# Dispatch to the experts, shared expert and weight splitting moved into the steps of the tanh recurrence

### What does this kernel compute?

```python
def _L1_cond2_ref(x, h0, Wx, Wh, b):
    xW = jnp.einsum('ntd,dh->nth', x, Wx) + b
    def step(h_prev, xw_t):
        h_next = jnp.tanh(xw_t + h_prev @ Wh)
        return (h_next, h_next)
    ...
def _L1_ffn_ref(x, gate_w, gate_b, shared_wg, shared_wu, shared_wd, experts_wg, experts_wu, experts_wd):
    router_logits = jax.nn.sigmoid(x @ gate_w + gate_b)
    expert_values, expert_indices = jax.lax.top_k(router_logits, k=TOP_K)
    expert_values = expert_values / jnp.sum(expert_values, axis=-1, keepdims=True)
    ...
    return x + _mlp(x, shared_wg, shared_wu, shared_wd) + expert_weighted
...
x = x + _L1_ffn_ref(_L1_cond2_ref(x, cond_1024, ...), ...)
```

### What does the change do?

`rnn_stage` and the first block of `moe_stage` become `rnn_dispatch_stage`. Token tiles are now the 16 newest steps of all 8 sequences (128 tokens) instead of 128 tokens of one sequence. While half h+1 is stepped, each engine does after each step cs the piece `tile_work(cs, ...)` for the tile of half h: logits, rows, shared expert, top two, counts, addresses, two row scatters. Per tile TensorE does 6 fp32 matmuls, 12 fp16 ones of 128 columns, 3 of 256 columns and 2 small ones. One expert's weights are split in every two halves. The last tile's work comes after the last step, and after it the table of tiles is made. `expert_stage` takes the 64 full tiles first and then one partial tile per expert; the padding rows are scattered at its start instead of ahead of it, and the output is stored in pieces of 16 steps. The core of the diff:

```diff
+            def tile_work(cs,tile,sp):
+                if cs==0:
+                    pe.wait_ge(h_fp32,tile*C+C)
+                    nc.tensor.matmul(pl[:,0:NE],h_tile(0,sp),gw[:,0],start=True,stop=False)
+                if cs==1: nc.tensor.matmul(pl[:,0:NE],h_tile(1,sp),gw[:,1],start=False,stop=True).then_inc(logits,1)
+                if cs==2:
+                    pe.wait_ge(kept,tile+1)
+                    turn_row(0,sp)
+                if cs==3: turn_row(1,sp).then_inc(row_turned,1)
+                if 4<=cs<8:
+                    if cs==4: pe.wait_ge(hs_lo,tile+1)
+                    for m in range(3*(cs-4),3*(cs-3)): last=upward(m,sp)
+                    if cs==7: last.then_inc(up_done,1)
+                if cs==9:
...
+                if cs==10:
+                    pe.wait_ge(x_copied,tile+1)
+                    residual(0)
+                if cs==11: residual(1)
+                if cs==13:
+                    pe.wait_ge(hid_lo,tile+1)
+                    downward(0); downward(1)
+                if cs==14: downward(2).then_inc(acc_done,1)
...
+                    for cs in range(C):
+                        step(half,cs,st)
+                        project_next(half,cs,st)
+                        tile_work(cs,it*2+q,1-st)
+            for cs in range(C):
+                step(NHALF-1,cs,1)
+                tile_work(cs,NT-2,0)
+            for cs in range(C): tile_work(cs,NT-1,1)
...
+                    for cs in range(C):
+                        step(half,cs,st)
+                        tile_work(cs,tile,1-st)
+                        if q==0 and cs in (6,9,13):
+                            if cs==6: act.wait_ge(w_loaded[0],it*48+96)
+                            high_weights(0,it,(6,9,13).index(cs))
...
+                if cs==7:
+                    after()
+                    done(nc.vector.tensor_scalar(gate[:,sp],top[:,0:2],tot[:,0:1],None,ALU.mult))
+                    for c in range(2): done(nc.vector.tensor_scalar(oh[:,c],expert[:,:],topf[:,c:c+1],None,ALU.is_equal))
+                    after()
+                    nc.vector.tensor_tensor(picked[:,:],oh[:,0],oh[:,1],ALU.add).then_inc(chosen,1)
...
+                if cs==15:
+                    dve.wait_ge(acc_done,tile+1)
+                    to=base[:,tile] if isinstance(tile,int) else base[:,bass.ds(tile,1)].rearrange("p a d -> p (a d)")
+                    done(nc.vector.tensor_copy(acc[:,:],pa)); after()
+                    assert n[0]==PER,n
+                    nc.vector.tensor_tensor(to,acc[:,:],pr[:,0:D],ALU.add).then_inc(kept,1)
...
+                if g==NF: sp.wait_ge(pads_sent,16*NE)
...
+            for e in range(NE):
+                nc.gpsimd.indirect_dma_start(rows_dram[:,:],bass.IndirectOffsetOnAxis(pad_row[:,e:e+1],0),pad[:,e,:],None).then_inc(pads_sent,16)
```

More of the change, by code:

```diff
@@ L1456, in _, with expert_weights, rnn_dispatch_stage @@
                     nc.scalar.activation(rs[:,j],ps_n[:,j,:],ACT.Sqrt,scale=1.0/D,bias=eps[:,0:1]).then_inc(rooted,1)
-def rnn_stage(nc, XT, HT, Wx, Wh, bias, h0T, T=T):
+def expert_weights(wall,part,x,w,k):
+    at={"gate":0,"up":2*I,"down":4*I}[w]+k*I
+    n=D if w=="down" else I
+    return wall[:,part,x,at:at+n] if isinstance(x,int) else wall[:,part,bass.ds(x,1),at:at+n].rearrange("p a n -> p (a n)")
+def rnn_dispatch_stage(nc, XT, HT, Wx, Wh, bias, h0T, gate_w, gate_b, swg, swu, swd, ewg, ewu, ewd, ident, wall, tile_row, group_experts, pad, pad_row, rows_dram):
     with ExitStack() as ctx:
@@ L1480, in _ @@
             sp.dma_start(b[0:1,:],bias.rearrange("(a n) -> a n",a=1)).then_inc(loaded,16)
+            load_expert(0,swg,swu,swd)
+            load_expert(1,ewg[NE-1],ewu[NE-1],ewd[NE-1])
+            sp.dma_start(gw[:,:,:],gate_w.rearrange("(k p) n -> p k n",p=P)).then_inc(gate_loaded,16)
+            sp.wait_ge(init,5)
+            sp.dma_start(gb[0:1,:],gate_b.rearrange("(a n) -> a n",a=1)).then_inc(gate_loaded,16)
+            sp.wait_ge(pads_made,1)
+            sp.dma_start(rows_dram[NE*REGION:NE*REGION+NE*P,:].rearrange("(t p) w -> p t w",p=P),pad[:,:,:]).then_inc(spare_sent,16)
+            with loop(nc,sp,NL) as it:
+                sp.wait_ge(w_lo,3*it+6)
+                one=[w[bass.ds(it,1)].rearrange("e a c -> (e a) c") for w in (ewg,ewu,ewd)]
+                load_expert(0,*one)
         @block.gpsimd
@@ L1485, in _, with stage @@
             nc.gpsimd.memset(zeros[:,:,:],0.0).then_inc(zeroed,1)
+            nc.gpsimd.memset(ones_f[:,:],1.0).then_inc(init,1)
+            nc.gpsimd.memset(all_ones[:,:],1.0).then_inc(init,1)
+            nc.gpsimd.memset(gb[:,:],0.0).then_inc(init,1)
             pool.wait_ge(zeroed,1)
-            pool.sem_inc(hist_saved,4)
-            def stage(st,half,before=0):
+            def stage(st,half,done):
                 n=0
@@ L1500, in _ @@
             stage(1,C//2,4)
[L1501 to L1507, removed]
+            nc.gpsimd.memset(before[:,:],1.0).then_inc(zeroed,1)
@@ new lines, in _, with scatter, scatters @@
+            nc.gpsimd.iota(row_i[:,:],pattern=[[P,2]],base=JUNK,channel_multiplier=1).then_inc(init,1)
+            def scatter(buf,c):
+                nc.gpsimd.indirect_dma_start(rows_dram[:,:],bass.IndirectOffsetOnAxis(row_of[:,buf,c:c+1],0),xrow[:,buf,:],None).then_inc(sent[c],16)
+            def scatters(tile,buf):
+                pool.wait_ge(tagged[1],tile+1)
+                pool.sem_inc(pool_passed,1)
+                scatter(1-buf,1)
+                pool.wait_ge(row_lo,tile+1)
+                pool.wait_ge(tagged[0],tile+1)
+                pool.sem_inc(pool_passed,1)
+                scatter(buf,0)
@@ new lines, in _ @@
+            pool.wait_ge(x_projected,1)
+            stage(0,C,8)
+            pool.wait_ge(first_rows,1)
+            for c in range(2): scatter(1,c)
+            for c in range(2): pool.wait_ge(sent[c],16)
+            with loop(nc,pool,NL) as it:
+                for q in range(2):
+                    pool.wait_ge(x_projected,it*2+q+2)
+                    stage(1-q,(it*C+q*(C//2)+3*(C//2))%(T//2),it*8+4*q+12)
+                    scatters(it*2+q,q)
+            scatters(NT-2,0)
+            scatters(NT-1,1)
@@ L1508, in _ @@
+            pool.wait_ge(tagged[1],NT+1)
+            scatter(1,1)
+            for c in range(2): pool.wait_ge(sent[c],16*(NT+1+c))
         @block.tensor
@@ new lines, in downward, with residual @@
+            def downward(n):
+                wpart,xpart=((0,0),(1,0),(0,1))[n]
+                return nc.tensor.matmul(pa,hid[:,xpart],expert_weights(wall,wpart,NE,"down",0),start=False,stop=(n==2),skip_group_check=True)
+            def residual(k): return nc.tensor.matmul(pa[:,k*P:(k+1)*P],xc[:,k],ident[:,:],start=(k==0),stop=False,skip_group_check=True)
+            def tile_work(cs,tile,sp):
[12 more added lines that the diff above has]
+                if cs==9:
+                    pe.wait_ge(chosen,tile+1)
+                    nc.tensor.matmul(pc[:,0:NE],before[:,:],picked[:,:],start=True,stop=True,skip_group_check=True)
+                    nc.tensor.matmul(pc[:,NE:2*NE],all_ones[:,:],picked[:,:],start=True,stop=True,skip_group_check=True).then_inc(counts,1)
+                    pe.wait_ge(row_lo,tile+1)
+                if cs==10:
[6 more added lines that the diff above has]
+                if cs==14: downward(2).then_inc(acc_done,1)
@@ new lines, in step @@
+            def step(half,cs,st,first=False):
+                par=cs%2; j=cs//2
+                for hpart,ready,wparts in ((0,hi_ready,(0,1)),(1,h_ready,(0,))):
+                    if not (first and cs==0): pe.wait_ge(ready, half*C+cs)
+                    for k in range(2):
+                        for u in range(2):
+                            for wpart in wparts:
+                                last=nc.tensor.matmul(pre(st,par)[:,u,j], whp[:,wpart,k,u*P:u*P+P], hp[:,k,hpart], start=False,stop=True,skip_group_check=True)
+                last.then_inc(pre_ready,1)
@@ L1516, in _, with project_next @@
+            def project_next(half,cs,st):
+                if cs<14:
+                    if cs==0: pe.wait_ge(x_staged, half*4+8)
+                    for n in range(2*cs,2*cs+2): last=project(1-st,n)
+                    if cs==13: last.then_inc(x_projected,1)
             pe.wait_ge(init,2); pe.wait_ge(wsplit,7); pe.wait_ge(h0split,4); pe.wait_ge(x_staged,4)
@@ L1518, in _ @@
             last.then_inc(x_projected,1)
[L1519 to L1532, removed]
+            for cs in range(C):
+                step(0,cs,0,first=True)
+                project_next(0,cs,0)
@@ new lines, in _ @@
+            pe.wait_ge(gate_loaded,32); pe.wait_ge(init,14)
+            nc.tensor.matmul(pl[:,0:NE],ones_f[:,:],gb[:,:],start=True,stop=True).then_inc(bias_made,1)
+            pe.wait_ge(w_hi,3); pe.wait_ge(w_lo,3); pe.wait_ge(bias_kept,1)
+            with loop(nc,pe,NL) as it:
+                for q in range(2):
+                    half,st=it*2+q+1,1-q
+                    for cs in range(C):
```

(250 more changed lines are left out.)

555 lines of the change are left out of this document (106 added, 449 removed).

### What did one profiled run look like?

One profiled execution on the slowest core, in us unless ns is written; L12 is line 12 of the kernel. 1 busy time (PEld: TensorE's weight loads), 2 busy tenths in 40 slices (PEclk: granted clock), 3 DMA queues, 4 the chain that ended last, 5 costly groups with the idle time before them and its releaser, 6 DMA issues. The chain is left out here.

```text
span 4292.8 us, 139659 instructions
## 1 busy us (share of the span) xinstructions
PE 3397.7 (79%) x56816; PEld 2438.4 (57%) x56816; DVE 2231.9 (52%) x6192; ACT 1538.2 (36%) x4958; POOL 1192.6 (28%) x1597
## 2 busy tenths in 40 slices
PE   6666638888888888299897499999999978885673
PEld 4443327777777777155542266666666656663562
DVE  4449744444444444388413578877777822225333
ACT  1112213333333333177302355555555523333231
POOL 0002260000010000133100355555555533333442
PEclk9789965555555555599778799999999955557897
DMA  3001000000000000310100100000000000003335
GB/s 118 0 29 39 20 20 3 3 3 3 3 3 3 3 3 3 85 23 22 35 0 0 45 2 2 2 2 2 2 2 2 2 6 0 0 0 94 116 114 174
DMA packets 105854, 106.57 MB, mean 25 GB/s; under 512 B 51627, under 2 KB 93044, under 8 KB 104761
## 3 DMA queue, kind: packets, MB, share of 16 engines
q1 hardware_dynamic: 97720, 78.68, 6.2%
q0 software_dynamic: 7680, 21.06, 1.4%
HBM read 71.10 MB, written 28.60 MB: 23 GB/s over the span
## 5 line engine op out<-in xcount | busy, mean ns | idle before, releaser
L638 PE MATMUL banks<-hp,whp 128*128 128x8 f16 x24576 | 741.6, 168 | 152.8 <-DVE hp L695 152.8
L638 PEld LDWEIGHTS banks<-hp,whp 128*128 128x128 f16 x24576 | 697.5, 104 | 234.1 <-DVE hp L695 233.3
L1527 PE MATMUL rnn_banks<-rnn_hp,rnn_whp 128*128 128x8 f16 x6144 | 286.5, 171 | 86.2 <-ACT rnn_hp L1539 21.3
L1527 PEld LDWEIGHTS rnn_banks<-rnn_hp,rnn_whp 128*128 128x128 f16 x6144 | 240.2, 106 | 165.2 <-ACT rnn_hp L1539 160.9
L661 ACT ACTIVATE ig<-banks 128x32 f32<-128x32 f32 x512 | 100.9, 197 | 610.1 <-PE banks L638 610.1
L1015 ACT ACTIVATE att_PH<-att_stp 128x1024 f16<-128x1024 f32 (+3 forms) x258 | 183.2, 710 | 374.3 <-PE att_stp L833 374.3
L690 DVE SCALAR_TENSOR_TENSOR carry<-ig 128x16 f32<-128x16 f32 x512 | 92.9, 182 | 426.8 <-ACT ig L661 426.8
L616 POOL COPY HT<-hist 128x128 f32 x64 | 21.2, 407 | 986.3 <-DVE hp L700 986.3
L1562 DVE TENSOR_TENSOR rnn_hp<-rnn_hist,rnn_hp 128x16 f16<-128x16 f32 x512 | 94.5, 185 | 337.0 <-ACT rnn_hist L1541 337.0
L1080 POOL TENSOR_TENSOR att_QK<-att_rot,att_QK 128x512 f16<-128x512 f32 x133 | 174.4, 1311 | 337.1 <-ACT att_QK L1007 337.1
L624 PE MATMUL banks<-xs,wxp 128*128 128x64 f16 x3168 | 264.3, 241 | 0.0
(11 more groups left out here) (552 smaller groups left out, 7464.4 us busy)
## 6 DMA issues: line engine op xcount, KB each, us to landing
exp_xt<-expert_rows_scratch SPq DMA_DIRECT2D x80, 129.0 KB, 2.1
edge_cb<-cols_scratch SPq DMA_DIRECT2D x16, 512.0 KB, 3.5
exp_found<-expert_found_scratch SPq DMA_DIRECT2D x16, 512.0 KB, 6.0
gen_w<-in_L_cond_W_dram SPq DMA_DIRECT2D x2, 3072.0 KB
mod_xn<-in_x_dram SPq DMA_DIRECT2D x8, 512.0 KB
XT<-in_xT_dram SPq DMA_DIRECT2D x1, 4096.0 KB
out_dram<-exp_ob SPq DMA_DIRECT2D x8, 512.0 KB, 3.6
attw_st<-in_L_attn_w_qkvT_dram SPq DMA_DIRECT2D x6, 512.0 KB
```

Of the source, the lines that this page charges most:

```text
L638: last=nc.tensor.matmul(out, whp[:,wpart,k,col:col+128], hp[:,k,hpart], start=False,stop=True,skip_group_check=True)
L1527: last=nc.tensor.matmul(pre(st,par)[:,u,j], whp[:,wpart,k,u*P:u*P+P], hp[:,k,hpart], start=False,stop=True,skip_group_check=True)
```

### How fast was the old version?

| | |
|---|---|
| time, median of 3 | 4336.14 us (4327.04 to 4336.68) |
| time of the profiled execution | 4294.77 us |
| its span | 4292.8 us |
| TensorE busy over the span | 3397.7 us (79%) |
| VectorE, ScalarE, GpSimd busy | 2231.9, 1538.2, 1192.6 us |
| mean granted TensorE clock | 0.746 |

### Did it help?

The edit saved 2.4% of the run time.

The kernel after takes 4228.05 us (median of 4, 4226.11 to 4234.15) against 4336.41 us: ratio 0.9756, 95% interval 0.9737 to 0.9774, 108 us less.

The account below looks back on a forecast made before the run. The prediction took the kernel, where the change acts, as bound by the recurrence's serial chain (TensorE, ScalarE, VectorE, TensorE); 4336 - 145 + 70 + 5 gave about 4266, pulled down to 4258 us, between 4190 and 4315.

Parts of the forecast that it names:

- The term for the block that goes: Between the last step and the experts: the block of about 170 us goes, about 145 us off the end.
- what stays: After the last step: the last tile's work, two scatters and the table of tiles, put at 25 us.
- The term for longer steps: In the recurrence: pieces lengthen steps by about 2.3 us a tile, over 31 tiles some 70 us.
- the forecast's own rule: In the recurrence: TensorE's pieces do not all fit into 0.31 us idle per step; six fp32 steps grow about 0.1 us.
- ScalarE's pieces should fit: In the recurrence: ScalarE's pieces should fit between two tanhs; no time was added for them.
- a clock that might rise: In the recurrence: denser TensorE work could lift the granted clock, 50 us or more off; forecast lowered to 4258.
- The small term: Further waits and the scatter of padding beside the first experts' groups: 0 to 15 us, taken as 5.
- The forecast's way to a slower kernel: In-order queues delay the chain: 0.35 us more in each of 496 steps, 174 us back, about 4365 us; no chance given.

### Why was the prediction right in direction, and where its terms missed?

- **Main cause, as forecast.** Routing, rows, shared expert and weight splitting stood alone between the last step and the experts, 199.5 us in a profiled execution of the kernel before that took 4330.12 us. 28.3 us of it are left, 171 us less, and the recurrence pays 53 us for it. That the gain is overlap was shown by the same pieces put behind each half's steps instead of between them: 4375.93 us, 148 us more than interleaved and 0.99% slower than the kernel before (interval 0.81 to 1.16%).
- **The term for the block that goes was too small.** The forecast took 170 us for this block less 25 us for what stays, 145 us. What stays was nearly right (28.3 us). The 170 us came from one profiled execution that was 41 us shorter than the others; profiled again, the same kernel showed 24 us more in this block and 16 us more in the experts. The longest wait behind the 24 us is that of a copy of ScalarE in the shared expert, which started 24.3 us behind its last matmul, after a long row of scatters, and 0.04 us behind it in the short execution: the shared expert then ended 21 us behind the scatters instead of 18 us ahead of them. The short execution's own time, 4294.77 beside a median of 4336.14 us, was the warning, and the sum should have carried it.
- **The term for longer steps was too large, and its prices were wrong.** Forecast: some 70 us, nearly all from TensorE's pieces that would not fit into 0.31 us of idle time. Measured: 52.9 us, made up otherwise. The steps with three fp16 matmuls in them, forecast 0.3 us longer, stayed at 0.85 us. An fp32 matmul of 128 columns was priced at half: the forecast divided 24.8 us by 128 records, but two records are one matmul of the program, so in the recurrence one costs 49.3/64 = 0.77 us and not 0.39. By the forecast's own rule, that what exceeds the 0.31 us of idle time lengthens the step, each of the four steps with such a matmul should then have grown by 0.46 us; three of them stayed within 0.1 us of the other steps (one of these once the table load beside it was gone), and only the step with the first residual matmul grew, to 1.13 or 1.16 us, about 10 us in all. So idle weight loads of one step do not say what fits; that the low-part matmuls and the tanh's latency leave TensorE free until the next high part is the likely reason, argued from the timeline and not tested. That the sum came near is in part luck: a price half of the real one met a rule that charged too much. The steps around a tile's end grew by 0.1 to 0.2 us. Every step is 0.02 us longer, some 10 us, also where no piece is in it; the fp32 state is now written with a stride (191 against 178 ns for that tanh), which was not tested alone.
- **A term was missing: function tables.** "ScalarE's pieces should fit" overlooked that tanh shares the loop with Sigmoid. Attention, ahead of the recurrence, uses Exp; each of the loop's 15 turns loaded a table ahead of its first tanh and another ahead of its first Sigmoid, 1.28 us each. One Sigmoid ahead of the first step removed all 30 loads and 15.4 us of the recurrence (4209.23 us). The Trainium skill, "ScalarE: Activation LUTs", section "Table sets: the hidden batching unit", says that tanh is in the set of exp and in that of sigmoid; by that rule one set serves the whole loop, and the run agrees. The Trainium skill, "ScalarE: Activation LUTs", section "What ACT_TABLE_LOAD costs", gives 1283 ns for the load, as the trace has it.
- **The clock.** The forecast leaned down by 8 us for a clock that might rise. It stayed at 0.50 (1.2 GHz) through the whole recurrence, although TensorE's busy share there rose from 80% (19.96 of 25 us) to 91% (18.13 of 20 us).
- **The small term was too small.** 5 us were allowed behind the recurrence, 13.9 came. First transpose to first Silu is 18.7 against 11.9 us: with the padding scatters under way a copy starts 9.3 us behind the transposes that it waits for. 8.2 us more are in the output, where 8 store issues of 0.47 us stand ahead of the next load. With the padding spread over the groups and the stores issued from the other queue the first wait went (10.7 us) and 3 us of the tail, but the groups behind the first Silu took 18 us longer, and the kernel was no faster (4232.37 us). So 5 of the 8.2 us in the output have no shown cause.
- **The sum.** For the block, the steps and the rest the forecast had -145, +70 and +5; measured were -171, +53 and +14 (and +2 ahead of the recurrence), 103 us less between two profiled executions and 108 between the medians. The errors of the terms partly cancelled. The forecast's way to a slower kernel, 0.35 us more in each of 496 steps, did not come: it was 0.11 us (52.9/496).

### What carries over to other kernels?

A serial chain of short steps can carry a whole neighbouring stage for little: count what each engine may do between its own two links of the chain, and judge a step by its period, not by one engine's idle row. Take the price of an operation per operation of the program, after counting how many records one makes. Before a new function goes into a loop, look for table loads in its turns. And compare the profiled execution's time with the others before taking a stage's length from it.

### What did the runs show that was not expected?

In six of the seven profiled executions, an engine that waits for TensorE while GpSimd's indirect scatters run often starts late, in the rows shown 0.9 to 4.0 us behind the end of the scatters: the Silu of an expert group (ScalarE's activation) 1.9 us behind its last matmul with four scatters and 4.7 us with six, a copy 24.3 us behind it in a row of 32 scatters, and the Silu 0.03 us with none under way. TensorE's own rows can thin out there too. In the kernel after, during the last padding scatters and shortly behind them, matmuls of one product start 1.4 to 2.1 us apart:

```profile
3970.85 0.27 PE L1931 MATMUL exp_hg<-exp_xT,expert_weights 128*128 128x128 f16 x1 [0.27 <-issue]
...
3972.94 0.27 PE L1931 MATMUL exp_hu<-exp_xT,expert_weights 128*128 128x128 f16 x1 [1.82 <-issue]
...
3974.35 0.26 PE L1931 MATMUL exp_hu<-exp_xT,expert_weights 128*128 128x128 f16 x1 [1.14 <-issue]
...
3975.76 0.59 PE L1931 MATMUL exp_hu<-exp_xT,expert_weights 128*128 128x128 f16 x4 [1.15 <-issue]
```

With the scatters of an expert group held until ScalarE was two groups further on, 2 of 20 Silus were late instead of 12, but the kernel took 68 us longer for other reasons. The first trace of the kernel before has the same scatters and no lateness. What puts an execution into the one or the other form, and whether the semaphore is raised late or the matmuls truly end late (a trace models the ends), stays open.
